# Twelve slots instead of eight for gathered rows in a graph block on one core

**Trace summary.** How to read it: one execution, slowest core, us unless ns; L and a number is a source line. 1 busy time by engine, 2 the same in 40 slices (tenths; PEclk the granted TensorE clock), 3 DMA queues, 4 the chain that set the end, 5 groups by cost and what they waited for, 6 DMA issues and landing times.

```text
span 618.7 us, 14491 instructions
## 1 busy us (share of the span) xinstructions
PE 539.3 (87%) x4515; PEld 464.8 (75%) x4516; DVE 476.4 (77%) x1893; ACT 255.5 (41%) x694; POOL 412.5 (67%) x443
## 2 busy tenths in 40 slices
PE   2429899989999778999999889999997999999960
PEld 1425565658888768989999788899996999999850
DVE  6975888876567478888878888788889888877765
ACT  2953543325766424333333343333331334434331
POOL 7637776755777777777777777777777777760005
PEclk9868999986999999999999999999998999999995
DMA  9546679782555654444444444444544444440006
GB/s 242 151 125 187 171 197 265 203 254 76 154 158 155 177 151 129 131 130 129 133 126 128 131 129 131 132 128 139 140 128 140 130 130 132 133 120 18 2 1 207
DMA packets 58777, 87.30 MB, mean 141 GB/s; under 512 B 13310, under 2 KB 45581, under 8 KB 58702
## 3 DMA queue, kind: packets, MB, share of 16 engines
q0 software_dynamic: 18816, 51.41, 29.7%
q1 hardware_dynamic: 38864, 33.38, 18.2%
q10 hardware_dynamic: 1022, 1.59, 0.9%
HBM read 70.33 MB, written 16.00 MB: 140 GB/s over the span
## 4 chain that ended last, share of the span: by engine, by line
PE 74%; DVE 13%; issue 4%; ACT 3%; DMA 2%; DVEq 1%; SPq 0%; POOL 0%
PE bank L1541 13%; PE bank L1522 13%; PE bank L1554 13%; PE bank L1326 9%; PE bank L1390 5%; PE bank L1512 3%; PE bank L1474 3%; PE bank L1464 3%; PE bank L1304 2%; PE bank L1330 2%; PE bank L1398 2%; DVE node_w L1291 2%; DMA acc<-in_x 1%; DVE onehot L899 1%; ACT acc L602 1%
## 5 line engine op out<-in xcount | busy, mean ns | idle before, releaser
L527 POOL DMA_INDIRECT rows<-table,src_t x392 | 377.1, 962 | 139.6 <-issue 100.9
L1326 PEld LDWEIGHTS bank<-onehot,rows 128*128 128x128 f16 x1568 | 86.3, 98 | 46.8 <-issue 39.1
L1326 PE MATMUL bank<-onehot,rows 128*128 128x96 f16 x1568 | 98.0, 207 | 21.4 <-issue 8.1
L912 DVE TENSOR_TENSOR acc<-bank,acc 128x192 f32 x196 | 69.2, 353 | 51.5 <-PE bank L1330 47.8
L1522 PE MATMUL bank<-node_w,acc 128*125 128x256 f32 x400 | 97.3, 387 | 0.0
L1541 PE MATMUL bank<-ctmp,node_w 128*128 128x125 f32 x800 | 95.6, 277 | 0.3
L1541 PEld LDWEIGHTS bank<-ctmp,node_w 128*128 128x128 f32 x800 | 91.4, 192 | 1.3 <-ACT ctmp L715 1.3
L1554 PE MATMUL bank<-node_w,work 128*125 128x256 f32 x400 | 90.9, 379 | 0.0
L899 DVE TENSOR_SCALAR onehot<-keyrow,key_t 128x96 f16<-128x96 f16 x392 | 83.9, 269 | 7.5 <-PE bank L1330 1.2
L1522 PEld LDWEIGHTS bank<-node_w,acc 128*125 128x125 f32 x400 | 74.0, 190 | 10.6
L1554 PEld LDWEIGHTS bank<-node_w,work 128*125 128x125 f32 x400 | 73.0, 188 | 9.8
(11 more groups left out here) (242 smaller groups left out, 789.4 us busy)
## 6 DMA issues: line engine op xcount, KB each, us to landing
rows<-table,src_t POOLq DMA_INDIRECT x392
xt_d<-acc SPq DMA_DIRECT2D x25, 125.0 KB
work<-xt_d SPq DMA_DIRECT2D x25, 125.0 KB
work<-xn_d SPq DMA_DIRECT2D x24, 128.0 KB
work<-base_d SPq DMA_DIRECT2D x24, 128.0 KB
xn_d<-acc SPq DMA_DIRECT2D x25, 112.0 KB
base_d<-work SPq DMA_DIRECT2D x25, 112.0 KB
out<-node_w SPq DMA_DIRECT2D x5, 560.0 KB
```

The source lines that it names most:

```text
L527: return pool.indirect_dma_start(into, None, table, bass.IndirectOffsetOnAxis(ap=idx, axis=0))
L912: dve.tensor_tensor(acc4[:, :, :, ds(col, NODES)], sums, acc4[:, :, :, ds(col, NODES)], ALU.add)
L1326: pe.matmul(bank[b][:, h * WIN:(h + 1) * WIN], rows_k[k][:, part * C + h * P:part * C + (h + 1) * P], hot_k[k], start=k == 0 and part == 0 ...
```

**Starting point.**

| | before |
|---|---|
| time, median of 3 (lowest to highest) | 620.06 us (617.63 to 622.31) |
| profiled execution: own time, span of the trace | 620.48 us, 618.7 us |
| TensorE matmul busy (share of the span) | 539.3 us (87%) |
| VectorE busy | 476.4 us (77%) |
| GpSimd busy | 412.5 us (67%) |
| ScalarE busy | 255.5 us (41%) |
| the gathers on GpSimd, 392 | 377.1 us, 962 ns each |
| idle time of GpSimd just before the gathers | 139.6 us |

**Task.**

```python
xn = layernorm(x)                                    # (3125, 256)
# graph convolution
u0 = xn @ root_weight + bias
for r in range(4):
    msg  = where((edge_type == r)[:, None], (xn @ rel_weight[r])[src], 0)
    ssum = segment_sum(msg, dst); cnt = segment_sum(edge_type == r, dst)
    u0  += ssum / maximum(cnt, 1)[:, None]
a = sigmoid(concat([u0, xn]) @ att_weight.T + att_bias)
g = tanh(u0) * a + xn * (1 - a)
# mix: q, k, v from xn, k and v normalised per head
kv  = einsum('bhnd,bhne->bhde', k, v) / 3125         # summed over all the nodes
ret = einsum('bhnd,bhde->bhne', q, kv) + xn
m   = gelu(ret @ w1 + b1) @ w2 + b2 + xn
x1 = x + g + m
# ffn on the normalised x1; the 1561 nodes with the largest router weights are kept
xn2 = layernorm(x1); weight = xn2 @ wr + br
y   = gelu(xn2 @ ffn_w1 + ffn_b1) @ ffn_w2 + ffn_b2
out = x1 + xn2 + where(kept, weight * y, 0)
```

**Change tried.**

`SLOTS` goes from 8 to 12, for `rows` (1 KB of each partition a slot) and for `onehot`. `mw2` no longer has an allocation of its own (2 KB of each partition) but lies in columns 3300 to 3811 of `work`, and `k_total`, which lay there, lies from column 3018. The waits in the program are the same but for the number of slots in them.

```diff
-SLOTS = 8
+SLOTS = 12
...
-        k_total = work[:, 3300:3300 + C]
+        k_total = work[:, 3018:3018 + C]
...
-        mw2 = sb("mw2", [P, 2, C], f32)
+        mw2 = work[:, 3300:3812].rearrange("p (a n) -> p a n", a=2)
...
-                      (mw2[:, :, :], mix_w2.rearrange("(a p) n -> p a n", p=P))]
+                      (mw2, mix_w2.rearrange("(a p) n -> p a n", p=P))]
```

**Outcome.** The kernel now needs 1.0% less time.

| | before | after |
|---|---|---|
| time, median of 6 runs (lowest to highest) | 619.32 us (617.63 to 622.31) | 613.41 us (610.98 to 614.31) |
| ratio after to before, 95% interval | | 0.9899 (0.9876 to 0.9923) |
| profiled execution: own time, span of the trace | 620.48 us, 618.7 us | 612.55 us, 610.7 us |
| GpSimd's idle time just before the 392 gathers | 139.6 us | 131.6 us |
| TensorE's idle time just before the sums of a group (L1326) | 21.4 us | 15.5 us |

What follows compares the result with a forecast made beforehand. The prediction took GpSimd's issue of gathers to set the pace where the change acts; four more gathers of lead at 1.25 us give 620.1 - 5.0 = 615.1 us, a gain of 0.8%, with a range of 612.0 to 619.0 us.

Steps and rivals of the forecast that it cites:

- The pace of GpSimd: From 150 us on, gathers set the pace at 1.25 us each; more slots help only where a gather waits for one.
- The feared lengthening by more transfers in flight: Strongest way to the other side: 0.03 us more on each of 320 gathers after 150 us, 9.6 us, about 625 us.
- The size of the lead, 4 x 1.25 = 5.0 us: Around the mix weights, GpSimd gets four gathers further ahead, 5.0 us, less than the 8.0 us of waiting for slots.
- The forecast for it, 2.1 us of waiting gone: For fourteen slots for rows, six for comparisons: the 2.1 us of slot waiting left goes, giving about 611.4 us.
- Where TensorE takes the lead up: In TensorE's idle time, 2.0 us between 150 and 180 us and 7.4 us between 210 and 240 us.
- the 5.0 us of the sum: All gathers after 151 us come 5.0 us earlier, and the later stages and the end move with them.
- No gain inside the node stage: The node stage itself gains nothing, as gathers do not wait for slots there.
- The new places cost nothing: Moving the mix weights and the k sums changes no wait and costs nothing.
- The chances: Whole kernel: faster by over 1% 0.24, within 1% 0.71, slower by over 1% 0.05.

**Why the prediction was right in its time and wrong in one of its steps.**

**The main cause.** A gather is one indirect DMA of GpSimd into a slot of `rows`, and two of them bring the rows of one group, which TensorE then sums; the mix stage runs from TensorE's first row of L1464 to its first of L1510, and the node stage follows it. Four more slots let GpSimd issue four more gathers while TensorE is held up around the making of the mix weights, and the mix stage after it then hardly waits for rows any more: it fell from 65.47 to 60.88 us in the traces, 4.6 us, where the median of the kernel fell by 5.9 us. Shown by putting parts back: where the first 120 gathers alone waited as with eight slots, the kernel took 617.3 us, and the mix stage 64.16 us; where all the later gathers alone did, 614.5 us and 60.76 us, close to the whole change (613.4 us). With twelve slots for rows and six for comparisons it took 613.3 us, with the old places of the weights too. Five of the six waits for a group in the mix stage before, 3.96 of 4.26 us, name no releaser. That they were for rows is seen by their coming and going: they are there, 4.07 and 2.42 us, with eight slots at the new places and with the first 120 gathers waiting as with eight, and gone in all five kernels whose first 120 gathers may use twelve or fourteen slots.

**The pace of GpSimd: right.** The claim was that gathers cost 1.25 us each on GpSimd with or without free slots, so that slots help only where one is awaited. After the change GpSimd still issues 24 gathers in 30 us (150 to 180 us) and 40 in 50 us of the node stage (400 to 450 us), and a gather takes 961 ns against 962. The feared lengthening by more transfers in flight did not come.

**The size of the lead, 4 x 1.25 = 5.0 us: right; what it was worth in time: right within the noise.** In both traces the last gather that waits for a slot waits for the sum of the same group, the 34th; it was the 75th gather before and is the 79th now. The 80th gather was issued 5.97 us after the first row of the mix stage before, and is issued 0.99 us after it now, 5.0 us earlier. The medians moved by 5.9 us, and the interval of the ratio, applied to 619.3 us, is 4.8 to 7.7 us. But not all of this need be the slots: the two kernels that have the new places and wait as with eight slots ahead of the mix stage took 0.9967 and 0.9960 of the time before, so that from them to the whole change (0.9899) it is 0.6 to 0.7%, about 4 us. With fourteen slots for rows the last gather that waited was the 81st, and the time 611.4 us. The forecast for it, 2.1 us of waiting gone, came out at 2.0 us by luck: only some 1.3 us of waiting went, the mix stage gained nothing (60.81 us), and the intervals of the two kernels overlap.

**Where TensorE takes the lead up: wrong in half.** The prediction counted on 2.0 us of idle time in the first 30 us of the mix stage and 7.4 us around the start of the node stage, and put a wait of 1.80 us there down to rows that had not landed although the row named VectorE's comparisons. The mix stage took up the whole lead: at its start four more gathers had been issued than before (79 to 75), at its end no more than before (127 in both). The reason is its pace: where nothing is awaited TensorE starts the sums of a group every 2.30 us there, and a group's two gathers take 2.50 us. The idle time at the start of the node stage stayed: 18.6 of 23.35 us busy before, 18.7 after. The wait of 1.80 us is still there with 1.71 us and the same releaser; VectorE makes these comparisons only after its last step of the mix, at 208.99 us in the trace after, 0.65 us before TensorE goes on. The row had named the right engine. TensorE's idle time in the whole mix stage was 65.47 - 59.41 = 6.1 us, and the prediction had read only its first 30 us. Of it 1.80 us was that wait for VectorE and 4.26 us were waits for a group, of which 0.66 are left. The other 0.9 us of the stage's 4.6 is less busy time for the same matmuls, and was not traced to a cause. So the waits that were there to be taken, 4.26 us, were less than the 5.0 us of the sum; that the time fell by more than that all the same is in part luck.

**No gain inside the node stage: right as far as the runs tell.** The waits for a slot there stay at the usual gap of 0.30 us or little above it in both traces, but for two of 0.69 and 0.45 us before. With all gathers from the 121st on waiting as with eight slots the kernel took 614.5 us; that is 1.1 us above the whole change, but within the intervals.

**The new places cost nothing: right; whether moved tiles bring something stays open.** To make room, the second mix weights and the k sums were moved within the on-chip memory. With twelve slots for rows and six for comparisons, the kernel took 613.32 us with the new places and 613.30 with the old. With eight slots the new places alone gave 0.9967 (0.9942 to 0.9991) of the time before, 1.7 us by the medians, and together with twelve slots of which the first 120 gathers could use only eight, 0.9960 (0.9939 to 0.9982). This was not traced to a cause. As the kernel with twelve slots and the old places has other tiles moved too, a gain of about 2 us from where tiles lie is not excluded.

**The chances.** Within 1% was given 0.71 and faster by over 1% 0.24, and the measured ratio of 0.9899 lies just beyond that bound; its interval holds both. The 0.9 us above the sum cannot be placed: the stretch ahead of the mix stage ended at 151.18 us in the one trace of the kernel before, at 149.32 and 150.05 us in two others that wait as with eight slots, and at 148.46 to 149.76 us in those with twelve or more. Between before and after, 0.7 us of it were eight matmuls of L1444, which took 3.62 us and then 2.88 as the granted clock came back to its higher level sooner. The trace of before also holds a wait of 1.53 us for a group at 75 us, long before any slot was awaited, which the trace after has not (TensorE's timeline of the kernel before):

```profile
75.04 0.50 PE L1326 MATMUL bank<-onehot,rows 128*128 128x96 f16 x8 [1.53 <-issue]
```

The 7.9 us between the two profiled executions are therefore probably more than the change is worth; the medians are what counts.

A gather's row on GpSimd tells when it was issued, not when its rows were there. In the kernel before, the 130th gather stands at 219.91 us with 0.94 us, and TensorE's sum of its group starts at 223.69 us, released by that transfer, 2.8 us after the row's end. This is as the Trainium skill has it ("Perfetto Trace Analysis", section "DMA Instruction — SWDGE (GPSIMD)"): the profiler's end of such an instruction is the end of generating descriptors, not of the data movement. The trace agrees, with those 2.8 us.

**What to carry to other kernels.**

Buffers ahead of a producer that is always at its own pace are worth at most one producer step each (here 1.25 us), and only up to the waiting for a buffer that the trace shows; sum those waits less the usual gap, multiply the new buffers by the step, and take the smaller. Then find the stage behind that takes the lead up: it is one where the consumer's step is shorter than the producer's (here 2.30 us against 2.50), and the gain ends with the consumer's waits there (4.26 us). Cut windows at its first and last row, not at fixed times: idle time that another engine sets (here VectorE's comparisons at a change of stage) is not taken up. If buffers are made room for by moving other tiles, time the moves alone beside them: here they showed 1.7 us, which remained unexplained. Give slots only to the tile that is awaited: the comparisons were made two groups ahead and did with six.

**What the runs showed of the hardware that was not expected.**

The clock granted to TensorE around the making of the mix weights differs between the traces by when it falls and comes back. Windows of the kernel before (length, busy us and instructions of TensorE, its weight loads, VectorE, ScalarE and GpSimd, then the granted clock as a share of full speed, DMA share and GB/s):

```profile
133.00:137.00 4.00, 2.22 (x11) 2.03 (x12) 2.79 (x6) 0.67 (x2) 1.51 (x2) 0.81 1.03 383
...
143.00:146.00 3.00, 3.00 (x15) 2.30 (x16) 0.99 (x7) 0.86 (x2) 1.87 (x2) 0.50 0.39 105
146.00:149.00 3.00, 3.00 (x8) 2.37 (x9) 2.85 (x10) 2.93 (x2) 2.17 (x2) 0.50 0.24 75
```

and of the kernel after:

```profile
133.00:137.00 4.00, 1.78 (x12) 1.50 (x12) 3.09 (x16) 0.31 (x1) 3.09 (x4) 0.89 1.03 380
...
143.00:146.00 3.00, 3.00 (x16) 2.21 (x16) 1.24 (x5) 2.12 (x3) 1.86 (x2) 0.50 0.31 93
146.00:149.00 3.00, 3.00 (x34) 2.74 (x32) 2.43 (x9) 1.68 (x1) 1.31 (x2) 0.94 0.29 87
```

From 137 to 146 us both ran at 0.50, the lower level of 1.2 GHz, after TensorE had been idle for about half of the stretch of 133 to 137 us. After the change the higher level came back within 146 to 149 us, and the eight matmuls of L1444, just ahead of the mix stage, took 2.88 us; before they took 3.62 us. It does not go with the slots: the kernel with twelve slots and the limit on its later gathers took 3.67 us for them, the one with fourteen slots 3.56, the one with eight slots and the new places 3.70 us.
